# Three edge input tiles per half graph made by VectorE instead of GpSimd and ScalarE

## The diff under test

VectorE makes tile 14 of the first, tile 13 of the second and tile 13 of the third chunk of each half graph, into a buffer of its own (`hidv`, three tiles for each half graph), about a half graph ahead, after the seventh accumulation of a chunk. Tile 14 was ScalarE's (add, then max with 0), the two tiles 13 were GpSimd's (max, then min with a large number). TensorE reads these from `hidv` and waits for a new semaphore. VectorE's layer loop has one more step unrolled.

```diff
--- before.py
+++ after.py
@@ -53,6 +53,7 @@
     PJ = J - AJ
     AR = 4
     HALF = 4
+    MADE = {0: 14, 1: 13, 2: 13}
     BIG = 3.0e38
 
     with ExitStack() as ctx:
@@ -95,6 +96,7 @@
         half_c = sb("half_c", [P, G])
         hid = sb("hid", [P, HR, PIECE, P])
         hida = sb("hida", [P, AR, AJ, P])
+        hidv = sb("hidv", [P, 2, len(MADE), P])
 
         xq = sb("xq", [P, G, P])
         adjq = sb("adjq", [P, G, P])
@@ -230,6 +232,7 @@
 
         s_hid = sem("hidden_ready")
         s_hida = sem("hidden_of_scalar_ready")
+        s_hidv = sem("hidden_of_vector_ready")
         s_z = sem("z_bank_ready")
         s_ss = sem("squares_summed")
         s_sd = sem("deviation_ready")
@@ -254,11 +257,11 @@
 
         LAGS = 5
 
-        def run_layers(engine, steps):
-
-            for t in range(LAGS + 1):
+        def run_layers(engine, steps, ahead=LAGS + 1):
+
+            for t in range(ahead):
                 steps(t, [0 <= t - lag < GROUPS for lag in range(LAGS + 1)])
-            with engine.Fori(LAGS + 1, GROUPS) as t:
+            with engine.Fori(ahead, GROUPS) as t:
                 steps(t, [True] * (LAGS + 1))
 
             for t in range(GROUPS, GROUPS + LAGS - 1):
@@ -384,6 +387,8 @@
                     sp.sem_inc(s_sturn)
                     sp.wait_ge(s_hida, (b - 1) * CHUNKS)
                     sp.sem_inc(s_sturn)
+                    sp.wait_ge(s_hidv, (b - 1) * 2 * len(MADE))
+                    sp.sem_inc(s_sturn)
                     load_ab(b, k)
                     for c in range(CHUNKS):
                         load_c(b, c, False)
@@ -553,9 +558,16 @@
                                          cb[:, c % CR, k * BANK * P:(k + 1) * BANK * P],
                                          start=True, stop=False, skip_group_check=True)
                         for m in range(k * BANK, (k + 1) * BANK):
-                            if m == PJ:
-                                pe.wait_ge(s_hida, b * CHUNKS + c + 1)
-                            made = hid[:, piece % HR, m % PIECE, :] if m < PJ else hida[:, c % AR, m - PJ, :]
+                            half, i = c // HALF, c % HALF
+                            if MADE.get(i) == m:
+                                pe.wait_ge(s_hidv, (b * 2 + half) * len(MADE) + i + 1)
+                                made = hidv[:, half, i, :]
+                            elif m < PJ:
+                                made = hid[:, piece % HR, m % PIECE, :]
+                            else:
+                                if m == PJ or MADE.get(i) == PJ:
+                                    pe.wait_ge(s_hida, b * CHUNKS + c + 1)
+                                made = hida[:, c % AR, m - PJ, :]
                             last = nc.tensor.matmul(z_of(c, m), made, w2c[:, :], start=False,
                                                     stop=(m == (k + 1) * BANK - 1), skip_group_check=True)
                         last.then_inc(s_z, 1)
@@ -709,6 +721,8 @@
                 at = buf * (2 * P) + (half % 2) * (HALF * J)
                 a_of = ab[:, :, :, :].rearrange("p b t n -> p (b t n)")
                 for m in tiles:
+                    if MADE.get(i) == PJ + m:
+                        continue
                     last = nc.scalar.activation(hida[:, i % AR, m, :], a_of[:, bass.ds(buf * (2 * P), P)], ACT.Relu,
                                                 bias=a_of[:, bass.ds(at + (P + i * J + PJ + m), 1)])
                 if m == AJ - 1:
@@ -842,7 +856,7 @@
                 if not (first and h < HR):
                     pool.wait_ge(s_z, (b * PIECES + h - HR + 1) * (PIECE // BANK))
                     pool.sem_inc(s_pturn)
-                for m in range(PIECE if h % PER == 0 else PIECE - AJ):
+                for m in range(PIECE if h % PER == 0 else MADE.get(h // PER % HALF, PJ) - PIECE if MADE.get(h // PER % HALF, PJ) < PJ else PIECE - AJ):
                     j = h * PIECE + m
                     last = nc.gpsimd.tensor_scalar(hid[:, h % HR, m, :], ab[:, buf, 0, :], BIG, ab[:, buf, 1, j:j + 1],
                                                    ALU.min, ALU.max)
@@ -1044,7 +1058,7 @@
                 if on[0]: l0_degree(t)
                 if on[2]: l1_attention(t - 2)
 
-            run_layers(dve, layers)
+            run_layers(dve, layers, LAGS + 2)
 
 
             def finish(b, k):
@@ -1080,6 +1094,20 @@
                                         adj_all[:, bass.ds(b, 1), c * J:(c + 1) * J].rearrange("p g j -> p (g j)"),
                                         ALU.mult).then_inc(s_wk, 1)
 
+            def loaded(n):
+                dve.wait_ge(s_ab2[0], (n // 2) * 32 + 32)
+                free(dve, s_ab2[1], ((n + 1) // 2) * 32)
+
+            def make(b, half, i):
+                ab_of = ab[:, :, :, :].rearrange("p b t n -> p (b t n)")
+                at = b % 2 * (2 * P)
+                j = (half * HALF + i) * J + MADE[i]
+                ops = (ALU.add, ALU.max) if MADE[i] >= PJ else (ALU.max, ALU.min)
+                nc.vector.tensor_scalar(hidv[:, half, i, :], ab_of[:, bass.ds(at, P)], ab_of[:, bass.ds(at + (P + j), 1)],
+                                        0.0 if MADE[i] >= PJ else BIG, *ops).then_inc(s_hidv, 1)
+
+            MAKE_AT = 6
+
             def edge_graph(b, first, last):
                 for c in range(CHUNKS):
                     g = b * CHUNKS + c
@@ -1104,11 +1132,22 @@
                         if (c, m) in FINISH and not first:
                             finish(b - 1, FINISH[c, m])
 
+                        if m == MAKE_AT and c % HALF - 1 in MADE:
+                            half = c // HALF
+                            if half == 0:
+                                make(b, 1, c % HALF - 1)
+                            elif not last:
+                                if c % HALF == 1:
+                                    loaded(b + 1)
+                                make(b + 1, 0, c % HALF - 1)
                         if m == INVERT_AT and not (last and c == CHUNKS - 1):
                             invert(g + 1, c + 1)
                         if m == WEIGH_AT and not (last and c == CHUNKS - 1):
                             weigh(g + 1, b + (c + 1) // CHUNKS, (c + 1) % CHUNKS)
 
+            dve.wait_ge(s_ab2[0], 32)
+            for i in MADE:
+                make(0, 0, i)
             l2_sum(LAST)
             l2_keep(LAST)
             invert(0, 0)
```

## What the kernel has to compute

```python
hi = jnp.einsum('bsh,hk->bsk', x, W1[:H])
hj = jnp.einsum('bsh,hk->bsk', x, W1[H:])
h = jax.nn.relu(hi[:, :, None, :] + hj[:, None, :, :] + b1)
y = jnp.einsum('bijk,kl->bijl', h, W2) + b2
y = _layernorm(y, gamma, beta)
out = jnp.einsum('bij,bijh->bih', adj, y)
# then x = _layernorm(x + out, axis=-1)
```

## Baseline

| | |
|---|---|
| Time, median of 3 runs | 2930.89 us (2929.18 to 2932.6) |
| The profiled execution, time | 2926.47 us |
| The profiled execution, span | 2924.6 us |
| GpSimd (POOL) busy | 2716.0 us (93%) |
| ScalarE (ACT) busy | 2790.5 us (95%) |
| VectorE (DVE) busy | 2644.2 us (90%) |
| TensorE (PE) busy | 2636.2 us (90%) |
| Chain that ended last | POOL 74%, issue 12%, ACT 7%, PE 4%, DVE 1% |

### Its profile

How to read it: one execution, slowest core, us unless ns; L and a number is a source line. 1 busy time by engine, 2 the same in 40 slices (tenths; PEclk the granted TensorE clock), 3 DMA queues, 4 the chain that set the end, 5 groups by cost and what they waited for, 6 DMA issues and landing times.

```text
span 2924.6 us, 101287 instructions
## 1 busy us (share of the span) xinstructions
PE 2636.2 (90%) x20130; PEld 2403.7 (82%) x20130; DVE 2644.2 (90%) x10517; ACT 2790.5 (95%) x18627; POOL 2716.0 (93%) x7515
## 2 busy tenths in 40 slices
PE   5888699999999999999999999999999999999997
PEld 4776488888888888888888888888888888888887
DVE  4878389999999999999999999999999999999998
ACT  3888599999999999999999999999999999999998
POOL 2556599999999999999999999999999999999998
PEclk9999899999999999999999999999999999999999
DMA  3343200000000000000000000000000000000000
GB/s 95 111 123 104 61 18 8 5 8 8 8 8 8 5 8 8 8 8 8 6 7 8 8 8 8 7 6 8 8 8 8 8 6 8 8 8 8 8 5 7
DMA packets 117243, 56.31 MB, mean 19 GB/s; under 512 B 32064, under 2 KB 115520, under 8 KB 117056
## 3 DMA queue, kind: packets, MB, share of 16 engines
q1 hardware_dynamic: 117056, 54.69, 6.9%
HBM read 35.78 MB, written 18.87 MB: 19 GB/s over the span
## 4 chain that ended last, share of the span: by engine, by line
POOL 74%; issue 12%; ACT 7%; PE 4%; DVE 1%; POOLq 1%; DMA 0%; SPq 0%; ACTq 0%; DVEq 0%
POOL hid L847 73%; ACT y L588 2%; ACT junk L722 1%; PE psum L400 1%; POOL fin L853 1%; ACT att L625 1%; PE psum L487 1%; DVE acc L1102 1%; POOLq L844 0%; PE psum L520 0%; PE psum L446 0%; ACT supp L655 0%; DMA rowB<-in_L_gnn_b_dram 0%; ACT crest L579 0%; ACT adjT L579 0%
## 5 line engine op out<-in xcount | busy, mean ns | idle before, releaser
L847 POOL TENSOR_SCALAR hid<-ab 128x128 f32<-128x128 f32 x7168 | 2481.5, 366 | 0.0
L1102 DVE SCALAR_TENSOR_TENSOR acc<-psum,wt,acc 128x128 f32<-128x128 f32 x8064 | 2154.3, 337 | 53.9
L722 ACT ACTIVATE junk<-psum 128x128 f32<-128x128 f32 x8192 | 2161.2, 384 | 7.9 <-PE psum L559 1.5
L722 ACT ACTIVATION_READ_ACCUMULATOR junk<-psum 128x1 f32 x8192 | 2042.5, 317 | 0.0
L559 PEld LDWEIGHTS psum<-w2c,hid 128*128 128x128 f32 x14336 | 1930.2, 192 | 70.6
L559 PE MATMUL psum<-w2c,hid 128*128 128x128 f32 x14336 | 1933.1, 275 | 0.0
L552 PE MATMUL psum<-cb,ones 128*128 128x512 bf16 x2048 | 782.1, 382 | 191.0 <-POOL hid L847 125.1
L712 ACT ACTIVATE hida<-ab 128x128 f32 (+1 forms) x1024 | 513.2, 514 | 0.0
L552 PEld LDWEIGHTS psum<-cb,ones 128*128 128x128 bf16 x2048 | 202.7, 99 | 297.6 <-DVE acc L1102 285.3
L559 PE MATMUL psum<-w2c,hida 128*128 128x128 f32 x2048 | 312.4, 275 | 0.0
L559 PEld LDWEIGHTS psum<-w2c,hida 128*128 128x128 f32 x2048 | 269.8, 192 | 0.1
(11 more groups left out here) (124 smaller groups left out, 1203.9 us busy)
## 6 DMA issues: line engine op xcount, KB each, us to landing
cb<-c_kept SPq DMA_DIRECT2D x512, 10.5 KB
c_kept<-c SPq DMA_DIRECT2D x48, 128.0 KB, 3.0
xq<-in_x_dram SPq DMA_DIRECT2D x16, 256.0 KB, 2.8
adjq<-in_adj_dram SPq DMA_DIRECT2D x16, 256.0 KB, 2.9
x_all<-in_x_dram SPq DMA_DIRECT2D x16, 256.0 KB, 3.4
adj_all<-in_adj_dram SPq DMA_DIRECT2D x16, 256.0 KB, 3.8
adjr<-in_adj_dram SPq DMA_DIRECT2D x16, 256.0 KB, 2.8
a_kept<-ats SPq DMA_DIRECT2D x16, 256.0 KB, 2.4
```

The lines of the kernel that those rows point to most:

```text
L722: last = nc.scalar.activation(junk[:, slot * J + m, :], z_of(c, m), ACT.Square, accum_out=ss[:, slot, m:m + 1])
L847: last = nc.gpsimd.tensor_scalar(hid[:, h % HR, m, :], ab[:, buf, 0, :], BIG, ab[:, buf, 1, j:j + 1], ALU.min, ALU.max)
L1102: nc.vector.scalar_tensor_tensor(out=a, in0=z_of(c, m), scalar=wt[:, slot, m:m + 1], in1=before, op0=ALU.mult, op1=ALU.add).then_inc(s_acc, 1)
```

## Measured

Faster: a run takes 0.88% less time than it did.

The changed kernel takes 2907.57 us (median of 4 runs, 2906.63 to 2909.53) against 2930.82 us before; the ratio of the two kernels over all their runs is 0.9912 with a 95% interval of 0.9901 to 0.9924 (the quotient of the two medians, 0.9921, lies in it). By the medians that is 23 us less. The profiled execution has a span of 2905.1 us against 2924.6.

The account below looks back on a forecast made before the run. GpSimd was taken to set the pace at 39.8 us a graph, VectorE to become the bottleneck after. At 39.4 us a graph, 64 x 0.4 = 26 us and perhaps a few more come off: 2902 us, range 2870 to 2936.

Parts of the forecast that it names:

- GpSimd sets the pace before, ScalarE stands just behind: Edge phase before: GpSimd issues clamps without a gap, 0.345 us each, one graph takes 39.8 us; ScalarE is just behind.
- GpSimd could fall to 38.4 us: Edge phase: four clamps fewer per graph, 4 x 0.345 = 1.38 us off GpSimd, would allow 38.4 us.
- A removed rectifier takes 0.1 to 0.3 us off ScalarE, which then needs near 39 us: Edge phase: two rectifiers per graph leave ScalarE, each shortening its queue 0.1 to 0.3 us; ScalarE put near 39 us.
- Six operations on VectorE cost 0.2 to 0.26 us each: Edge phase: VectorE's six added operations per graph, at 0.20 to 0.26 us pitch, add 1.2 to 1.56 us of work.
- VectorE becomes the bottleneck, at 39.5 to 39.9 us, less where its waits for ScalarE shrink: Edge phase: VectorE's need, 38.3 us before, becomes 39.5 to 39.9 us a graph and eats most of GpSimd's gain.
- The sum of 39.4 us a graph and 26 us plus a few: Whole kernel: 39.4 us per graph saves 64 x 0.4 = 26 us, a few more if operations cost under 0.2 us.
- The other side, VectorE at 0.3 us per operation or GpSimd held up: Edge phase: added operations cost VectorE, or delay GpSimd, 0.3 us each; VectorE needs 40.1 us, kernel near 2950; slower 0.18.

## Afterwards

### Why the prediction held, and which of its steps missed

The main cause: GpSimd set the pace before, at 39.81 us a graph, and four of its 112 clamps, 1.38 us of work, were taken away. The graph then fell only to 39.57 us, because two other engines need as much: VectorE with its six new tiles, and ScalarE with its two rectifiers fewer or with all of them. With GpSimd's tiles moved alone the kernel already stood at 0.9921 of the time before (the full change: 0.9912), and with all of VectorE's added work taken away it stayed at 0.9896, at 39.56 us a graph. With the other rectifier off ScalarE, the one behind the deviation, it came to 0.985 (39.36 us a graph), and with that and VectorE's added work away to 0.9793 (38.94 us).

- **GpSimd sets the pace before, ScalarE stands just behind.** Right. Moving only ScalarE's tile gave no gain (1.0056), moving only GpSimd's gave all of it. The Trainium skill, "Perfetto Trace Analysis", section "Identifying the Most-Contended Engine", takes the engine of the highest occupancy for the one to relieve first. In the edge phase before, that was ScalarE, with 2443.48 of 2450 us busy against GpSimd's 2438.53; the measurement decides for GpSimd. Two engines at 99.5% and more can't be ranked by their busy time, as overlapping records hide short waits.
- **GpSimd could fall to 38.4 us.** Nothing contradicts it: in the changed kernel it waits 51.1 us for free buffers, and it still waited 15.5 us in the kernel that ran at 38.94 us a graph. No run goes lower.
- **A removed rectifier takes 0.1 to 0.3 us off ScalarE, which then needs near 39 us.** This is the step that failed. It had seen that the deviation waits for the last accumulator read, and still booked at least 0.1 us. The runs showed nothing: in the kernel with VectorE's added work away the deviation starts 0.63 us after the start of the last square with a rectifier between and 0.65 us without, and a graph took 39.51 us with all of ScalarE's rectifiers and 39.56 us with two fewer of them. The rectifier was free, as filling of a wait, and ScalarE needed 39.56 us, not 39. The error did not show in the time, as VectorE's need lay as high: that is luck. The same operation behind the deviation costs 0.30 us: leaving that one out instead took the ratio from 0.9896 to 0.9793 with VectorE's work away and from 0.9912 to 0.985 in the full change. That the end of the accumulator read releases the deviation agrees with the Trainium skill, "Perfetto Trace Analysis", section "DVE / Act Engine Instruction (TENSOR_ADD, Activation, etc)", by which the reported end is the acknowledged write that pushes the semaphore: the gap from that end to the deviation's start was 0.03 us in both cases timed here.
- **Six operations on VectorE cost 0.2 to 0.26 us each.** Right in size, at the upper end: in the full change the next operation starts 0.26 us after a made tile in the mean (0.19 to 0.41), and once a graph VectorE first waits some 0.22 us more to know that the next graph's input is loaded, so 0.30 us each in all. Making each tile twice raised the time from 0.9912 to 1.0172, 0.20 us for each of the 384 added operations by the medians and 0.29 us in the one profiled execution. The Trainium skill, "VectorE: DVE Perf Modes", section "Mode 2×_2P — use both read ports for one tensor", has fp32 tensor-scalar operations in SBUF run at two results a cycle; the trace shows little of it on these small tiles: 0.19 us from start to start at best and 0.26 us in the mean, the same as the 0.26 us of an accumulation.
- **VectorE becomes the bottleneck, at 39.5 to 39.9 us, less where its waits for ScalarE shrink.** Right, but half of the story. In the changed kernel VectorE runs at 39.57 us a graph and never waits for ScalarE in the edge phase (before: 58.7 us of such waits). It had taken its need without the tiles as 38.3 us; an estimate from the kernel with the added work away is 37.9 us, and the dearer operations made up for that. What it did not see is that ScalarE stands at the same height: taking VectorE's added work away left the time within 5 us.
- **The sum of 39.4 us a graph and 26 us plus a few.** Measured 39.55 us and 23 us. Of the 23 us the shorter graphs make 17, not 26 and more; most of the rest is a first graph that finishes 3.2 us earlier, for which the sum had no term.
- **The other side, VectorE at 0.3 us per operation or GpSimd held up.** The price came close, the loss did not come: 0.30 us each on 37.9 us, not on 38.3, makes 39.7 us (39.57 measured) and not the 40.1 of that case. GpSimd did run slower when only ScalarE's tile was moved (112 clamps in 39.12 us, not 38.77), for a reason that stays open.

Not settled either: why the first finished graph lies 3.2 us earlier than before. In the kernel with only GpSimd's tiles moved it did not (450.3 us).

### What to carry to other kernels

When several engines run within 1% of each other, relieving the first gives only the distance to the second: here 0.25 of the 1.38 us taken off GpSimd. When two engines then stand at the same height, relieving one of them alone gives little (about 5 us for VectorE, 18 us for ScalarE), and it takes both to gain (0.9793 against 0.9912). Ask of an operation what its successor waits for: one that fills the wait for an earlier result is free where it stands, and its removal gives nothing, while the same operation behind that wait costs its full pitch. The chain of waits tells which engine sets the pace, not what relieving it is worth; here it rightly named VectorE, for 58%, and taking VectorE's new work away gave 5 us.

### What the runs showed of the hardware

After a run of sixteen squares with accumulator reads, at 0.25 us from start to start, an operation on ScalarE that needs the last sum started 0.63 us after the start of the last square (0.65 us with nothing between), and an independent operation placed in between cost nothing. Behind a chunk where nothing stood between, the squares' records are 0.26 us long and not 0.40, and grow again by 0.01 us with each one; from start to start it stays 0.25 us. Small gaps between the squares shorten the wait behind them: with 0.58 us of gaps a graph the deviation follows the last square, with nothing between, by 0.49 us in the mean, with 0.04 us of gaps by 0.65 us. VectorE's operation on a 128 x 128 fp32 tile in SBUF with two steps took 0.27 to 0.49 us by its record and held the next one back 0.19 to 0.41 us. GpSimd's clamp of 128 x 128 fp32 is not of one speed: 112 of them took 38.77 us in the kernel before and 39.12 us with one ScalarE tile moved to VectorE, without a gap in either.
